# Product-key layer: building the gates of 16 tokens of one half at a time instead of 16 of each half, with the vector engine's look-ups placed between the gate multiplies

### What is the reference?

```python
def _L1_ffn_ref(inputs, bn_gamma, bn_beta, w_q, keys_p, down, up):
    KD, NH, K = (128, 8, 8)          # NK = 64
    ...
    q = (xn @ w_q.T).reshape(b, s, 2, NH, KD).transpose(2, 0, 1, 3, 4)
    sim = jnp.einsum('pbnhd,hkpd->pbnhk', q, keys_p)
    scores, idx = jax.lax.top_k(sim, K)
    all_scores = (scores[0][..., :, None] + scores[1][..., None, :]).reshape(b, s, NH, K * K)
    all_idx = (idx[0][..., :, None] * NK + idx[1][..., None, :]).reshape(b, s, NH, K * K)
    sc, pk = jax.lax.top_k(all_scores, K)
    indices = jnp.take_along_axis(all_idx, pk, axis=-1)
    wd = down[indices]
    hmid = jnp.einsum('bnd,bnhkd->bnhk', inputs, wd)
    hmid = jax.nn.sigmoid(sc) * jax.nn.gelu(hmid, approximate=False)
    wu = up[indices]
    return jnp.einsum('bnhk,bnhkd->bnd', hmid, wu)
```

### Which lines change?

- The gates are built in 8 groups of 16 tokens, each of one half and in one PSUM bank (6 and 7 in turn), instead of 4 pairs of groups in two banks each. The matmuls are the same 384 for each tile; those of groups 0 to 3 all read partitions 0 to 63, those of groups 4 to 7 partitions 64 to 127. Banks 3 and 4 are no longer used for gates, and the wait of the second build on the evaluation is gone.
- DVE multiplies one group at a time, each with its own signal, and the six look-up steps of the next tile stand between its gates; `place` follows the last gate.
- PE turns the entering tile's `h` after four of eight evaluation blocks instead of after three.

```diff
--- before.py
+++ after.py
@@ -2102,7 +2102,7 @@
     TILES = B * NT
     XS, HS = 4, 3
     per = 512 // EB
-    PAIRS = P // per // 2
+    GROUPS = P // per
     st = Stage(nc, "pk")
     sb = st.sb
     wq, keys, wk = sb("wq", [P, 2 * NH, C]), sb("keys", [P, 2 * NH, NK]), sb("wk", [P, KC, 2 * NH * NK])
@@ -2135,17 +2135,13 @@
     vals_ready, vals_turned = st.mark("vals_ready"), st.mark("vals_turned")
     onehot_ready, parted, blocks_ready, rows_ready = st.mark("onehot_ready"), st.mark("parted", 3), st.mark("blocks_ready", 3), st.mark("rows_ready")
     downed, raised = st.mark("downed", 8), st.mark("raised", 8)
-    built, gated = st.mark("gates_built", PAIRS), st.mark("gated", PAIRS)
+    built, gated = st.mark("gates_built", GROUPS), st.mark("gated", GROUPS)
     upped, added = st.mark("upped"), st.mark("added")
 
     def tiles():
 
         for n in range(-2, TILES):
             yield [m if 0 <= m < TILES else None for m in (n + 2, n + 1, n)]
-
-    def gates_of(pair, half):
-
-        return bank[(6, 3)[pair % 2] + half][:, :].rearrange("p (j t) -> p j t", t=per)
 
     tokens = lambda a, n: a.rearrange("b t c -> (b t) c")[bass.ds(n * P, P), :]
 
@@ -2238,21 +2234,18 @@
                 m = project(T_, bank[3 + jb % 2], [down[:, kt, j, :] for kt in range(KC)], blocks(hT[n % HS]), col=(j % 4) * P)
             m.then_inc(downed.sem, 1)
 
-        def build(n, pair):
-
-            if pair == 0:
+        def build(n, tg):
+            if tg == 0:
                 T_.wait_ge(*blocks_ready.at(n))
                 T_.wait_ge(*rows_ready.at(n))
-            if pair == 1:
-                T_.wait_ge(*raised.at(n))
-            if pair > 1:
-                T_.wait_ge(*gated.at(n, pair - 1))
+            if tg > 1:
+                T_.wait_ge(*gated.at(n, tg - 1))
+            to = bank[6 + tg % 2][:, :].rearrange("p (j t) -> p t j", t=per)
             for u in range(per):
-                tok = pair * per + u
+                tok = tg * per + u
+                ps = slice(0, 64) if tok < 64 else slice(64, P)
                 for part in range(3):
-                    for half, ps in enumerate((slice(0, 64), slice(64, P))):
-                        m = T_.matmul(gates_of(pair, half).rearrange("p j t -> p t j")[:, u, :], rowhot[ps, tok, :], blockhot[ps, part, tok, :],
-                                      start=part == 0, stop=part == 2)
+                    m = T_.matmul(to[:, u, :], rowhot[ps, tok % 64, :], blockhot[ps, part, tok % 64, :], start=part == 0, stop=part == 2)
             m.then_inc(built.sem, 1)
 
         def raise_up(n):
@@ -2271,18 +2264,18 @@
             if apply == 0:
                 T_.wait_ge(*tables_loaded.at(0))
             if apply is not None:
-                for jb in range(3):
+                for jb in range(4):
                     evaluate(apply, jb)
             if enter is not None:
                 turn_h(enter)
             if apply is not None:
-                for jb in range(3, 8):
+                for jb in range(4, 8):
                     evaluate(apply, jb)
             if enter is not None:
                 match(enter)
             if apply is not None:
-                for pair in range(PAIRS):
-                    build(apply, pair)
+                for tg in range(GROUPS):
+                    build(apply, tg)
             if choose is not None:
                 turn_vals(choose)
             if apply is not None:
@@ -2433,14 +2426,12 @@
                 m = V.tensor_tensor(rowhot[:, ts, :], rep(turned[:, 0, ts], 2, P), rep(iota128[:, :], 1, 16), ALU.is_equal)
             m.then_inc(rows_ready.sem, 1)
 
-        def gate(n, pair):
-            if pair == 0:
+        def gate(n, tg):
+            if tg == 0:
                 V.wait_ge(*raised.at(n))
-            V.wait_ge(*built.at(n, pair + 1))
-            for half in range(2):
-                a = act[:, :, half * 64 + pair * per:half * 64 + (pair + 1) * per]
-                m = V.tensor_tensor(a, a, gates_of(pair, half), ALU.mult)
-            m.then_inc(gated.sem, 1)
+            a = act[:, :, tg * per:(tg + 1) * per]
+            V.wait_ge(*built.at(n, tg + 1))
+            V.tensor_tensor(a, a, bank[6 + tg % 2][:, :].rearrange("p (j t) -> p j t", t=per), ALU.mult).then_inc(gated.sem, 1)
 
         def add(n):
             V.wait_ge(*upped.at(n))
@@ -2475,13 +2466,13 @@
                 take_h(enter)
             if choose is not None:
                 best_pairs(choose)
-                for step in range(6):
-                    look_up(choose, step)
+            for tg in range(GROUPS):
+                if apply is not None:
+                    gate(apply, tg)
+                if choose is not None and tg < 6:
+                    look_up(choose, tg)
+            if choose is not None:
                 place(choose)
-            if apply is not None:
-                for pair in range(PAIRS):
-                    gate(apply, pair)
-            if choose is not None:
                 spread(choose)
         add(TILES - 1)
```

### Where does the old version spend its time?

The page is one execution under the profiler, slowest core; times in us unless marked ns, Lnnn a source line. Parts: engine busy times, 40 slices in busy tenths (PEclk is TensorE's granted clock), DMA queues, the critical chain, the costliest instruction groups (busy, mean ns, idle before and its releaser), DMA issues. The chain is left out here.

```text
span 7478.2 us, 176982 instructions
## 1 busy us (share of the span) xinstructions
PE 6066.2 (81%) x72100; PEld 4269.2 (57%) x72100; DVE 5824.8 (78%) x10537; ACT 3453.1 (46%) x7490; POOL 3122.3 (42%) x1651
## 2 busy tenths in 40 slices
PE   6455555599996779899999889899778778999998
PEld 5455554477775644444444444444455557887888
DVE  8899999555546769888899889899555557777776
ACT  4333333233323467777777777777344421121221
POOL 1000000111110059899999999999422212322222
PEclk8767777799998889999999999999889879999999
DMA  3211111211102231111112021110111110000000
GB/s 99 62 38 47 46 42 34 67 32 39 40 12 107 96 101 30 52 39 37 44 34 53 28 54 39 38 43 28 42 50 40 39 67 8 8 9 8 8 8 6
DMA packets 385826, 312.46 MB, mean 42 GB/s; under 512 B 169444, under 2 KB 354791, under 8 KB 384647
## 3 DMA queue, kind: packets, MB, share of 16 engines
q1 hardware_dynamic: 382566, 300.75, 13.8%
q10 hardware_dynamic: 2464, 0.26, 0.0%
HBM read 193.93 MB, written 106.95 MB: 40 GB/s over the span
## 5 line engine op out<-in xcount | busy, mean ns | idle before, releaser
L1858 POOL TENSOR_TENSOR ss_ch<-ss_h,ss_c_all 128x1024 f32<-128x1024 f32 x1024 | 2411.9, 2385 | 295.7 <-DVE ss_h L1881 287.0
L1881 DVE TENSOR_TENSOR_SCAN ss_h<-ss_decay,banks 128x1024 f32<-128x1024 f32 x1024 | 2295.2, 2276 | 280.4 <-PE banks L1784 259.5
L1784 PE MATMUL banks<-ss_diag,ss_dxT 128*32 128x256 f32 x32768 | 1965.8, 386 | 219.9 <-DVE ss_h L1881 145.4
L1784 PEld LDWEIGHTS banks<-ss_diag,ss_dxT 128*32 128x32 f32 x32768 | 1033.1, 111 | 1289.2 <-DVE ss_h L1881 442.3
L1837 ACT ACTIVATE ss_decay<-ss_dt,ss_neg_a 128x510 f32<-128x510 f32 x2048 | 1359.6, 711 | 431.6 <-DVE ss_h L1881 427.5
L627 PE MATMUL banks<-ms_rprod,ident 128*128 128x128 f32 x2048 | 466.6, 400 | 509.8 <-DVE ms_rprod L713 509.7
L1828 ACT ACTIVATE ss_diag<-ident,ss_bT 128x128 f32<-128x128 f32 x2048 | 694.9, 387 | 237.6 <-PE banks L1784 228.5
L2187 POOL TENSOR_TENSOR pk_blockhot<-pk_onehot,pk_parts 128x2048 bf16<-128x2048 bf16 x96 | 345.4, 3626 | 994.2 <-DVE pk_parts L2428 994.2
L627 PEld LDWEIGHTS banks<-ms_rprod,ident 128*128 128x128 f32 x2048 | 431.4, 262 | 539.8 <-DVE ms_rprod L713 475.8
L1047 DVE TENSOR_REDUCE l_nmax<-banks 128x2 f32<-128x512 f32 (+1 forms) x512 | 318.1, 621 | 342.2 <-PE banks L1032 340.7
L651 ACT ACTIVATE ms_square<-ms_S 128x256 f32<-128x256 f32 x512 | 213.5, 417 | 712.8 <-DVE ms_S L762 704.5
(11 more groups left out here) (295 smaller groups left out, 9687.9 us busy)
## 6 DMA issues: line engine op xcount, KB each, us to landing
ss_c_all<-keep_cn SPq DMA_DIRECT2D x512, 64.0 KB, 2.1
ss_dt<-keep_dt SPq DMA_DIRECT2D x256, 128.0 KB, 3.7
keep_v<-ms_cx_values SPq DMA_DIRECT2D x32, 512.0 KB, 2.8
l_va<-keep_v SPq DMA_DIRECT2D x32, 512.0 KB, 5.4
l_kf<-keep_k SPq DMA_DIRECT2D x32, 256.0 KB, 3.1
keep_x<-l_x SPq DMA_DIRECT2D x32, 256.0 KB, 2.2
keep_xc<-si_xc SPq DMA_DIRECT2D x16, 512.0 KB, 3.7
keep_zs<-si_zs SPq DMA_DIRECT2D x16, 512.0 KB, 4.7
```

What stands on the lines that cost most here:

```text
L1784: m = T_.matmul(inp[u % 2][s * CB:(s + 1) * CB, g, :, t * P:(t + 1) * P], inputs[i % 2][0][:, g, t, u * CB:(u + 1) * CB], diag[slot][:, g, ...
L1858: G_.tensor_tensor(whole(ch[u % CHS]), whole(h[u % 4]), whole(c_all[slot]), ALU.mult).then_inc(weighed, 1)
L1881: V.tensor_tensor_scan(whole(h[u % 4]), whole(decay[u % 4]), whole(inp[u % 2]), 0.0, ALU.mult, ALU.add).then_inc(scanned, 1)
```

### What were the times without the change?

| what | value |
|---|---|
| time, median of 3 | 7479.98 us (7473.87 to 7483.66) |
| profiled execution | 7479.98 us, span 7478.2 us |
| mean granted TensorE clock | 0.913 |
| PE busy | 6066.2 us (81%) |
| DVE busy | 5824.8 us (78%) |

### What did the forecast say?

PE was taken to set the pace. Over 31 tiles the change adds +37 to +50 us or, somewhat likelier, +112 us; taking +90 us, the forecast was 7570 us, range 7515 to 7605 us.

### Faster or slower?

New time over old: 1.0141, so slower.

The changed kernel takes 7585.45 us (median of 4, 7574.54 to 7589.43) against 7478.4 us (median of 4) for the kernel before: a ratio of 1.0141, 95% interval 1.0124 to 1.0158, or 107 us more. Its profiled execution took 7606.2 us, with a span of 7604.4 us; 14.8 us of the distance to the span before arose ahead of the stage that changed (the first build starts at 6136.77 us in place of 6121.98 us) and belong to code that is the same in both.

What follows compares the result with a forecast made beforehand.

Steps and rivals of the forecast that it cites:

- matmuls of one half may come at half the rate: In PE's gate builds: 32 ns a matmul in place of 16; +3.6 us a tile, +112 us in all, held somewhat likelier.
- the one tile it compared with: The tile before the change, from first build at 6644.20 to projection at 6654.63, spending 10.43 us.
- the look-ups between the gates are on the path: On DVE: six look-ups of 0.72 us between the gates, and place, 0.62 us behind the last, lengthen the path.
- its sum for 16 ns: First build to projection: 11.6 to 12.0 us in place of 10.43, +1.2 to +1.6 us a tile.
- its sum for the slow rate: First build to projection: builds 11.9 us, then last gate, place and turning 2.1 us; 14.0 us, +3.6 us.
- its two cases: Over 31 tiles: +37 to +50 us at 16 ns a matmul, or +112 us at half that rate, held somewhat likelier.
- The later turn of h: PE turning h later in the evaluation costs nothing, as matching begins 9 us behind it.
- the way to a faster kernel: Finer groups remove issue idle, look-ups hide in DVE's waits, projections start 2.3 us earlier: 7408 us; chance of faster 0.05.

### Why was the prediction right in direction and size, and where its terms missed?

**The main cause.** The change keeps consecutive small matmuls in one half of the partitions, and there they come every 29 ns in place of 16 ns: the matmuls that build the gates of a tile take 11.27 us in place of 8.50 us, 89 us over 32 tiles. The whole stretch from the first build to the projection grows by 99 us (9.93 to 13.04 us a tile), the sum of three terms. The rate adds the 89 us. The finer gates give 21 us back: the last multiply covers one bank (0.69 us) and not two (1.28 us), and with nothing else behind it the projection starts 0.78 us after the last build in place of 1.43 us. And 31 us are added by `place`, the vector engine's last step for the next tile, which now stands behind the last gate, and by TensorE's turning of the values that it makes. Two runs isolate the rate. With the order of the matmuls alone changed in the kernel before it took 7528 us, 46 us more; with both groups of a build taken from one half, but the two banks still alternating, 7559 us, 77 us more, and builds of the same 11.27 us. So staying in one half is enough, whichever bank is written. Whether the halves could alternate at 16 ns into a single bank, no run shows.

Matmuls that take 1.8 times as long (29.4 over 16.3 ns, busy time over count) made the builds only a third longer (8.50 to 11.27 us), because the kernel before could not use its rate: its bursts at 16 ns broke off for 0.6 to 1.7 us on issue, with stretches of 128 matmuls 3.47 or 3.75 us apart, 27 or 29 ns for each. Builds at 29 ns are no faster than those stretches came, and the idle on issue went from 70.1 us to none. The Trainium skill, in "Runtime: NRT & Kernel Launch", section "Instruction fetch mechanics", states that instructions are refilled in blocks of 256; the stretches of 128 matmuls with 128 weight loads agree with that. No run changes the supply of instructions by itself.

The Trainium skill, in "TensorE: Matmul & The Clock Gate", Part 3, "The mechanism", states that a weight load overlaps with matmuls in flight only when its row group differs; the 29 and 16 ns agree with it. No run here separates the weight load from its matmul, so why the matmuls of one half stay 29 ns apart stays open. The same page of the Trainium skill, in Part 1 ("Wait — 56ns, not 53.3ns?"), gives about 25 ns as the least distance of two matmul starts, however small they are. In one half this case shows 29 ns, in agreement; with the halves alternating it shows 16 ns, and there the measurement decides.

**That matmuls of one half may come at half the rate.** Right, and held for somewhat likelier than not: the bound was 32 ns, measured were 29. For this case the prediction put 14.0 us from first build to projection, +3.6 us for each tile and +112 us in all; measured were 13.04 us, +3.1 us and +99 us. Two terms were too large: the builds were put at 11.9 us (31 ns a matmul) and took 11.27 us, and gate, place and turning behind the last build were put at 2.1 us and took 1.77 us. And the one tile it compared with took 10.43 us where the mean of 32 is 9.93 us, which hid 0.5 us of the cost.

**That the look-ups between the gates are on the path.** The prediction said at first that all the vector engine's new work is on the path; its sum for 16 ns had the look-ups in it, its sum for the slow rate only gate, place and turning. At the slow rate, which came out, the look-ups cost nothing: a group takes 1.40 us to build, a gate and a look-up together at most 1.37 us, and ahead of the last gate the vector engine still waits 0.71 us for TensorE. With place moved ahead of the last two gates, look-ups left where the change puts them, the kernel took 7524 us, 61 us less than changed; with all look-ups ahead of the gates 7521 us. So place behind the last gate is the whole cost of the vector engine's new order, 31 us on the path and the rest in what its idle does to the clock. For 16 ns the step is not settled: with the halves still alternating and the look-ups between and behind the four gates the kernel took 7598 us, 115 us more than before, but there a look-up stood behind the last gate, where the change has none, and the look-up ahead of that gate ended together with the last build.

**The clock was left out of the sum.** The 1.28 us in which TensorE waits for place cost more than themselves. Behind them the granted clock fell from 1.00 to 0.50 in many tiles, and a projection then mostly took 15.6 to 15.8 us in place of 14.08 us, in 20 tiles of 32 against 11 of 32 before. With that idle filled by unused matmuls, and the projection starting no earlier, none of 32 was slow and the kernel took 7556 us, 30 us less. The kernel before paid for its own idles too (472.5 us of projections, where 450.6 us is the least measured), so the change added only 12 us by this.

**How near the number came is luck in part.** The +90 us of the forecast lay between its two cases, +37 to +50 us and +112 us. In the case that came out the sum was 112 us and the stage took 99 + 12 = 111 us longer, but only because the oversized terms (some 13 us too much on balance) and the missing one (12 us) pull opposite ways.

**The later turn of h, and the way to a faster kernel.** The prediction put the later turn at nothing. The end of a projection to the next build took 562.8 us before and 562.8 us after, summed, so it costs nothing. The way to a faster kernel was that finer groups take the idle on issue away and the look-ups hide in waits. Both happened, but the idle went with matmuls that came no faster than the stretches of 128 had come before, and the builds came out longer and not shorter.

### What carries over to other kernels?

Small matmuls that use half of the partitions should alternate between the halves, as the kernel before had them, each half with a bank of its own (that the banks must differ too is not shown); sorting them by half for simpler buffering gives that up. Read the rate of pipelined matmuls from busy time over count, never from the mean of one, and look at what broke off the bursts before: a cap that is already there absorbs much of the loss. Put what another engine waits for ahead of the last item of a loop and not behind it; here 1.28 us of idle ahead of dense fp32 matmuls often cost 1.7 us more in them.

### What did the runs show of the hardware?

Each half keeps its own pace in both kernels. Inside a burst of the kernel before, the starts of matmuls come in pairs, one of each half: the two of a pair begin less than 8 ns apart, and the next pair follows some 25 ns later, so that either half starts one matmul every 29 ns. After the change the starts are 29 ns apart, in one half. The change did not slow a half; it left the other one idle.

Slow projections (over 15 us) became more frequent with the idle of TensorE just ahead of them, read from the timeline of one profiled run of each kernel:

| idle ahead of the projection | kernel | slow of 32 |
|---|---|---|
| none | changed, with unused matmuls in the idle | 0 |
| 0.28 us | changed, with all look-ups ahead of the gates | 0 |
| 0.28 us | changed, with place ahead of the last two gates | 0 |
| 0.88 us | before, with the matmuls of one half after those of the other | 4 |
| 0.88 us | before, with both groups of a build from one half | 6 |
| 0.88 us, and idle on issue in the builds | before | 11 |
| 1.28 us | changed | 20 |
| 2.60 us in the tile shown, and idle on issue in the builds | before, with look-ups between the gates | 31 |

These are the usual idles of each kernel. The last tile, which turns no values, has 1.38 us in the kernel before and in the three made from it, and its projection was slow in all four; it is counted in the 4, 6, 11 and 31. The fall was not sure in any one tile: the same 0.88 us of idle stood ahead of a projection of 14.08 us and of one of 15.70 us. An idle does not only cost its length but a chance of some 1.7 us behind it.

A change of half once in 48 matmuls also helped: 10.68 in place of 11.27 us for a tile's builds, 0.59 us for 6 more changes in a tile (7 in place of 1), or 0.10 us each. This is an estimate from the two lengths.
